# Splitting the routed blocks of a mixture-of-experts layer into three parts, with the padding stored one bin at a time

## The diff under test

The blocks come in three parts instead of two: 24 as before, 13 further full ones, and 54. The tables are made three times: the third is made in blocks 11 to 16. The second part counts full blocks only, as the first does, and so reads no padding; the first load of the third part (block 37) waits for the padding. The 28 stores of padding go out one or two at a time behind the loads of blocks 14 to 36, where before they went out seven ahead of block 16, seven ahead of block 20 and fourteen ahead of block 24.

```diff
+NM = 13
 assert NB <= P and NA * BLK <= EARLY * U * P - NP * (BLK - 1)
-PART_OF = (0, NA)
-NBS = (NA, NB - NA)
+assert (NM - 1) * BLK < N - NA * BLK - NP * (BLK - 1)
+PART_OF = (0, NA, NA + NM)
+NBS = (NA, NM, NB - NA - NM)
...
-GROUPS = [(p, b, min(GB, PART_OF[p] + NBS[p] - b)) for p in range(2) for b in range(PART_OF[p], PART_OF[p] + NBS[p], GB)]
-PADS_BEFORE = (4, 5, 6, 6)
+GROUPS = [(p, b, min(GB, PART_OF[p] + NBS[p] - b)) for p in range(3) for b in range(PART_OF[p], PART_OF[p] + NBS[p], GB)]
+PADS_FROM, PADS_TO = 14, PART_OF[2]
+PADS_DONE = [NP * max(b - PADS_FROM, 0) // (PADS_TO - PADS_FROM) for b in range(PADS_TO + 1)]
...
-                def pad_regions(first):
-                    _, values = nc.values_load_multi_w_load_instructions(
-                        tails[0:1, first:first + NP // 4], engines=[mybir.EngineType.SP], min_val=0, max_val=ROWS - BLK,
...
-                    for k in range(NP // 4):
-                        start = (first + k) * REG
...
+                lot = {}
+
+                def pad_region(k):
+                    if k == 0:
+                        sp.wait_ge(s_tails, 1)
+                    if k % (NP // 4) == 0:
+                        _, lot["starts"] = nc.values_load_multi_w_load_instructions(
+                            tails[0:1, k:k + NP // 4], engines=[mybir.EngineType.SP], min_val=0, max_val=ROWS - BLK,
+                            skip_runtime_bounds_check_because="made on the chip by counting into existing regions")
+                    at = nc.s_assert_within(lot["starts"][k % (NP // 4)], k * REG, k * REG + N,
+                                            skip_runtime_bounds_check_because="a region holds all tokens")
+                    sp.dma_start(rows_d[bass.ds(at, BLK), :].rearrange("(a r) w -> a (r w)", a=16),
+                                 pad_c.ap().rearrange("(a r) w -> a (r w)", a=16)).then_inc(s_pad, 16)
...
-                        if p:
+                        if p == 2:
                             sp.wait_ge(s_pad, 16 * (NP + 1))
...
                         sp.dma_start(xb[:, b % RX, :], rows_d[bass.ds(values[k], BLK), :]).then_inc(s_xb[b % RX], 16)
+                        if b < PADS_TO:
+                            for bin_no in range(PADS_DONE[b], PADS_DONE[b + 1]):
+                                pad_region(bin_no)
 
                 for g in range(len(GROUPS)):
-                    for quarter, at in enumerate(PADS_BEFORE):
-                        if at == g:
-                            if quarter == 0:
-                                sp.wait_ge(s_tails, 1)
-                            pad_regions(quarter * NP // 4)
                     load_group(g)
...
                 def turn_table(p):
+                    if p == 2:
+                        pe.wait_ge(s_tabd, 6)
                     pe.wait_ge(s_spread, p + 1)
...
                     if b == 9:
                         turn_table(1)
+                    if b == 15:
+                        turn_table(2)
...
-                    nc.vector.tensor_scalar(blocks_f[:, 0, :], count[:, :], 1.0 / BLK, (BLK - 1) / (2.0 * BLK) * (1 if p else -1),
+                    nc.vector.tensor_scalar(blocks_f[:, 0, :], count[:, :], 1.0 / BLK, (BLK - 1) / (2.0 * BLK) * (1 if p == 2 else -1),
...
-                def start_second_part():
-                    nc.vector.tensor_scalar(taken[:, :], cum[:, len(SHIFTS) % 2, LEAD - 1:LEAD + NP], float(NA), None, ALU.min
+                def take_blocks(p):
+                    done = 3 * p
+                    nc.vector.tensor_scalar(taken[:, :], cum[:, len(SHIFTS) % 2, LEAD - 1:LEAD + NP], float(NBS[p]), None, ALU.min
...
                     if b == 10:
                         write_tables(1)
+                    if b == 11:
+                        take_blocks(1)
+                    if b == 12:
+                        blocks_of_bins(2)
+                    if b == 13:
+                        ends_of_bins(2)
+                    if b == 14:
+                        bins_of_blocks(2)
+                    if b == 16:
+                        write_tables(2)
```

More of the change, by code:

```diff
@@ L236, in build @@
             "yb_ready"))
-        TBK, UBK, DBK, TABLE = [SA, SB], [PTA, PTB], [XB, W0], [W0, W1]
+        TBK, UBK, DBK, TABLE = [SA, SB], [PTA, PTB], [XB, W0], [W0, W1, W1]
         def runs(s, lo=0, hi=NS - 1):
@@ L311, in _ @@
                     body(s, s // 2, s % 2)
-                def pad_regions(first):
-                    _, values = nc.values_load_multi_w_load_instructions(
-                        tails[0:1, first:first + NP // 4], engines=[mybir.EngineType.SP], min_val=0, max_val=ROWS - BLK,
-                        skip_runtime_bounds_check_because="made on the chip by counting into existing regions")
-                    for k in range(NP // 4):
-                        start = (first + k) * REG
[L320 to L323, removed]
+                lot = {}
[10 more added lines that the diff above has]
+                                 pad_c.ap().rearrange("(a r) w -> a (r w)", a=16)).then_inc(s_pad, 16)
                 def load_group(g):
@@ L976, in write_tables @@
                                             ).then_inc(s_tabd, 1)
-                def start_second_part():
-                    nc.vector.tensor_scalar(taken[:, :], cum[:, len(SHIFTS) % 2, LEAD - 1:LEAD + NP], float(NA), None, ALU.min
+                def take_blocks(p):
+                    done = 3 * p
+                    nc.vector.tensor_scalar(taken[:, :], cum[:, len(SHIFTS) % 2, LEAD - 1:LEAD + NP], float(NBS[p]), None, ALU.min
                                             ).then_inc(s_used, 1)
-                    dve.wait_ge(s_used, 1)
+                    dve.wait_ge(s_used, done + 1)
                     nc.vector.tensor_tensor(used[:, :], taken[:, 1:NP + 1], taken[:, 0:NP], ALU.subtract).then_inc(s_used, 1)
-                    dve.wait_ge(s_used, 2)
-                    dve.wait_ge(s_tabd, 1)
+                    dve.wait_ge(s_used, done + 2)
+                    dve.wait_ge(s_tabd, done + 1)
                     nc.vector.scalar_tensor_tensor(out=first_row[:, 0:NP], in0=used[:, :], scalar=float(BLK),
                                                    in1=first_row[:, 0:NP], op0=ALU.mult, op1=ALU.add).then_inc(s_used, 1)
-                    dve.wait_ge(s_used, 3)
+                    dve.wait_ge(s_used, done + 3)
                 ends = cum[:, len(SHIFTS) % 2, LEAD:LEAD + NP]
@@ L1079, in _ @@
                     body(s, s // 2, s % 2)
-                start_second_part()
+                take_blocks(0)
                 def find_and_select(r):
```

## What the kernel has to compute

```python
x = x + attention(layernorm(x), ctx, ctx, mask, Wq, bq, Wk, bk, Wv, bv, Wo, bo)   # 16 heads of 8
xt = layernorm(x).reshape(8192, 128)
probs = softmax(gelu(xt @ wg1 + bg1) @ wg2)                  # 8 experts
top_vals, top_idx = top_k(probs, 2)
gates = zeros_like(probs).at[arange(8192)[:, None], top_idx].set(top_vals)
h = gelu(einsum('nd,edh->enh', xt, w_in))                    # hidden width 256
o = einsum('enh,ehd->end', h, w_out)
x = x + einsum('ne,end->nd', gates, o)
```

## Where the time went without the edit

| | before |
|---|---|
| median of 3 runs | 608.31 us (607.37 to 609.44) |
| the profiled execution's own time | 604.78 us |
| span of its profile | 602.9 us |
| PE busy | 500.7 us (83%) |
| DVE busy | 474.2 us (79%) |
| ACT busy | 391.1 us (65%) |
| POOL busy | 273.1 us (45%) |
| mean granted TensorE clock | 0.974 |

### One profiled run, no edit

One profiled execution on the slowest core, in us unless ns is written; L12 is line 12 of the kernel. 1 busy time (PEld: TensorE's weight loads), 2 busy tenths in 40 slices (PEclk: granted clock), 3 DMA queues, 4 the chain that ended last, 5 costly groups with the idle time before them and its releaser, 6 DMA issues.

```text
span 602.9 us, 19119 instructions
## 1 busy us (share of the span) xinstructions
PE 500.7 (83%) x6643; PEld 378.7 (63%) x6643; DVE 474.2 (79%) x1587; ACT 391.1 (65%) x723; POOL 273.1 (45%) x451
## 2 busy tenths in 40 slices
PE   2789998888888888888888887873896999999992
PEld 1355654554554555555555555663896999999991
DVE  7689999999999999999999998853663666566661
ACT  2565886776886876867867766752463666566660
POOL 5223126356355365364364343466353545455552
PEclk9999999999999999999999998887998999999997
DMA  4354212222222212211110111424355333333300
GB/s 123 76 173 118 57 21 74 64 66 61 63 65 64 61 53 67 72 54 54 45 53 16 45 38 39 118 91 149 104 168 153 96 108 109 96 105 91 75 20 1
DMA packets 41806, 46.86 MB, mean 78 GB/s; under 512 B 9738, under 2 KB 33555, under 8 KB 41248
## 3 DMA queue, kind: packets, MB, share of 16 engines
q1 hardware_dynamic: 34016, 32.14, 20.1%
q0 software_dynamic: 5984, 12.90, 6.3%
q10 hardware_dynamic: 1712, 0.59, 0.4%
HBM read 28.52 MB, written 18.58 MB: 78 GB/s over the span
## 4 chain that ended last, share of the span: by engine, by line
DVE 35%; PE 30%; issue 16%; SPq 9%; ACT 4%; DMA 2%; another core or an unknown queue 2%; POOL 1%; ACTq 0%; POOLq 0%; DVEq 0%
PE probs_t L569 12%; PE bank L580 12%; DVE smax L829 9%; DVE rden L841 7%; SPq L263 4%; DVE sm L833 3%; DVE rows L851 2%; DVE stat L806 1%; PE scores L560 1%; SPq L322 1%; DVE stat L857 1%; DVE negmask L823 1%; DVE left L898 1%; PE probs_t L407 1%
## 5 line engine op out<-in xcount | busy, mean ns | idle before, releaser
L1285 POOL DMA_INDIRECT out<-yb,token_row x91 | 89.8, 986 | 94.6 <-DVE yb L1144 59.2
L720 ACT ACTIVATE pt<-probs_t 128x1024 f32<-128x1024 f32 x64 | 65.6, 1024 | 84.6 <-PE probs_t L407 53.1
L767 ACT ACTIVATE hb<-probs_t 128x512 f32<-128x512 f32 x91 | 54.4, 598 | 89.7 <-PE probs_t L569 54.2
L569 PE MATMUL probs_t<-xbT,wi 128*128 128x128 f32 x728 | 99.5, 281 | 15.0 <-issue 14.5
L569 PEld LDWEIGHTS probs_t<-xbT,wi 128*128 128x128 f32 x728 | 90.8, 196 | 16.6 <-issue 15.1
L580 PE MATMUL bank<-wo,hb 128*128 x728 | 98.6, 280 | 0.5 <-issue 0.5
L391 PE MATMUL scores<-kx,qT 64*64 64x512 f32 x512 | 69.7, 614 | 28.0 <-DVE sm L833 18.6
L580 PEld LDWEIGHTS bank<-wo,hb 128*128 128x128 f32 x728 | 90.7, 196 | 0.7 <-issue 0.6
L829 DVE TENSOR_REDUCE smax<-scores 128x16 f32<-128x1024 f32 x64 | 77.9, 1217 | 10.0 <-PE scores L397 7.0
L1140 DVE SCALAR_TENSOR_TENSOR part<-bank,gate,xb 128x128 f32<-128x128 f32 x91 | 31.9, 351 | 66.9 <-PE bank L580 34.6
L1248 POOL DMA_INDIRECT routed_rows<-rows,pos x64 | 64.3, 1004 | 37.1 <-DVE pos L924 18.6
(11 more groups left out here) (119 smaller groups left out, 870.1 us busy)
## 6 DMA issues: line engine op xcount, KB each, us to landing
xb<-routed_rows SPq DMA_DIRECT2D x91, 132.5 KB
ctx_in<-ctx_t SPq DMA_DIRECT2D x16, 256.0 KB, 2.8
x_in<-x SPq DMA_DIRECT2D x16, 256.0 KB, 3.5
kx<-kT SPq DMA_DIRECT2D x248, 16.0 KB
routed_rows<-padding_rows SPq DMA_DIRECT2D x29, 132.5 KB
out<-yb,token_row POOLq DMA_INDIRECT x91
mask_in<-mask SPq DMA_DIRECT2D x16, 64.0 KB, 4.4
wi_all<-w_in SPq DMA_DIRECT2D x1, 1024.0 KB, 8.7
```

Of the source, the lines that this page charges most:

```text
L569: last = nc.tensor.matmul(UBK[b % 2][:, (2 * j + c) * BLK:(2 * j + c + 1) * BLK], wi[:, b % RH, j, c * P:(c + 1) * P], xbT[:, b % RH, :], ...
L720: nc.scalar.activation(pt[:, :, :].rearrange("p j q -> p (j q)"), PT2[:, :], ACT.Copy).then_inc(s_ptev, 1)
L1285: nc.gpsimd.indirect_dma_start(out=out, out_offset=bass.IndirectOffsetOnAxis(ap=token_row[:, b % RY:b % RY + 1], axis=0), in_=yb[:, b % RY ...
```

## On the chip

Change in run time: +0.97%.

The changed kernel is slower: 613.41 us (median of 10 runs, 611.25 to 615.15) against 607.0 us for the kernel before (10 runs beside it); ratio 1.0097, 95% interval 1.0074 to 1.012.

The account below looks back on a forecast made before the run. The prediction took TensorE to set the pace where the feed-forward blocks begin. From 608.3 us it took 6.2 (padding wait) and 1.5 (shorter stall) and added 1.7 (third build): 602.3 us, range 598.0 to 606.5.

Parts of the forecast that it names:

- I expect no new stall: Load of block 37, third part: waits for spread stores but goes out ten blocks early, 10 x 1.8 us against about 5.
- Removing the wait for padding: Block 24, start of the second part: TensorE's 4.6 us wait and 1.6 us of slow matmuls go, 6.2 us saved.
- A shorter stall at 412 us: TensorE's 8.96 us stall coinciding with the first seven padding stores: spreading them may save 1.5 us, 0 to 5 possible.
- The third build of tables: Blocks 11 to 16: perhaps 5 us of small VectorE operations plus three transposes, charged 1.7 us because VectorE has slack.
- The rival that the prediction named: Blocks 14 to 36: longer stretch of stores delays engines' issue, another 8.96 us, about 611 us; chance of slower 0.07.

## Looking back

### Why the prediction was wrong

The prediction was 602.3 us (598.0 to 606.5), 0.83 for faster; the kernel took 613.41 us, 1% more than the 607.0 us before.

**The main cause.** The third part starts at block 37, and its groups of four at 37, 41, 45 and so on. Their expert numbers lie 8 bytes behind a multiple of 32 in the table, so that TensorE's load of eight numbers starts unaligned and reaches beyond a 32-byte boundary. At each of twelve groups the blocks fell 0.7 to 1.2 us further behind the kernel before, 10.28 us between block 36 and block 88. (A block's time is that of its last VectorE operation, in the profile after less the profile before.) Up to block 36 the change had won 3.73 us, which leaves a loss of 6.55 us; the medians differ by 6.41. With the third part's numbers put 24 bytes further on in the table, so that they are aligned again, the kernel took 602.98 us, and over these blocks it moved against the kernel before by only 0.07 us. With only TensorE's load aligned and ScalarE's left unaligned it took 604.63 us. The kernel before, with its table shifted by 8 bytes and nothing else changed, took 621.92 us against 607.16.

**The step that failed: "I expect no new stall" behind block 36.** The prediction looked only at the transfers: whether the stores and the load of block 37 would land in time. They did: on SyncE's queue the load waited 1.3 us for the last stores, and TensorE did not wait for it. For everything else from block 37 on the prediction charged nothing. But the size of the middle part sets the addresses from which these blocks' expert numbers are loaded, and that load stands in TensorE's order ahead of its matmuls. Before the change its cost did not show: with aligned groups TensorE is busy for 20.00 of 20 us between 540 and 560 us. After the change it is busy for 18.76 of 20 us there.

**Removing the wait for padding, expected to give 6.2 us.** It gave 6.56: from block 21 to block 24 the kernel after went from 4.92 us behind to 1.64 us ahead. Both parts of the term were right: the wait itself, and the slow matmuls behind it, 1.71 us for eight instead of 0.89.

**A shorter stall at 412 us, expected to give 1.5 us.** It gave nothing. TensorE stood 9.10 us with two single stores ahead of the gap, 8.96 us with a burst of seven. So the burst did not make it that long, and what does stays open; no run took it apart.

**The third build of tables, expected to cost 1.7 us.** Too small: from block 12 to block 18 the kernel after lost 4.11 us (from +0.82 to +4.93). In blocks 11 and 12 it had won 1.42 us, so that it comes to 2.7 us from block 9 to block 21. The two go together by the timelines: the second part's one-hot table shrank from 67 blocks to 13 (1.26 us to 0.36 us on VectorE), and 1.12 us for which TensorE stood behind it fell away; the third part's table brings 1.05 us of it back later. The prediction assumed that VectorE's slack would hide all but 1.7 us. But each block's own VectorE work waits in order behind the one-hot table, and TensorE stood 0.86 us behind that; and its three transposes stand in its own order behind VectorE's `spread_out`, for which it stood 0.79 us. No run left the third build out, so this account rests on the timelines alone.

**The sum without the failed step.** The padding gave 6.6 us, blocks 0 to 9 cost 0.3 us more than before, the third build 2.7 us: together -3.6 us, so about 603.4 us from 607.0; the kernel with aligned loads measured 602.98. The forecast would have held for that kernel, and partly by luck: the 1.5 us that were not won and a build 1.0 us dearer make it 2.5 us too low, and half of this was made up because the kernel before measured 1.3 us less over 10 runs than over the first 3.

**The rival that the prediction named** (the longer stretch of stores delays the engines' issue again in blocks 14 to 36, about 611 us) came near the time for a wrong reason: blocks 19 to 36 ran at 1.89 to 1.90 us each, no slower than before, and the loss of blocks 14 to 18 is that of the third build by the timeline. The main loss began at about 486 us of the span; the last store was issued at about 470 us.

### What to carry to other kernels

When a change moves where a part of the work begins, ask which addresses move with it, above all those of tables that engines load into registers in the middle of their stream. Here a shift of 8 bytes cost about 0.85 us a group, 10 us in all, more than the wait that the change removed; three unused entries ahead of the part put it right, and a first group of another size should, which no run tried. A gap that comes at a fixed beat of blocks, and that the profile puts down to issue, is a reason to look at the program's order for what its records leave out.

### What the runs showed of the hardware

- A register load of eight 4-byte numbers on TensorE cost nothing visible here when they lay within one aligned stretch of 32 bytes, and 0.74 to 0.98 us a group when they started 8 bytes behind a multiple of 32 (the changed kernel, block by block, against the same kernel with aligned loads). A 64-byte boundary is not needed. In the compiled program the table begins 32 bytes behind a multiple of 64, so that in the changed kernel the load of block 37 crosses none of those, and it stepped by 0.96 us; that of block 41 crosses one and stepped by 0.81 us.
- The Trainium skill ("DMA: Bandwidth & Descriptors", section "Latency and other measured facts") puts the floor of a `tensor_load` at about 600 ns. An estimate from that figure: one more such access for each group would cost about 0.6 us, of the same order as the steps. No run here shows one load by itself.
- Whether it is the crossing or the unaligned start that counts is not settled. Loads that start unaligned and cross nothing showed no step (four numbers at block 89 of the changed kernel) and 0.34 us (six numbers at block 88 of the shifted kernel before), but they are shorter too.
- The same unaligned load on ScalarE cost nothing visible here: with TensorE's aligned and ScalarE's not, the time was 604.63 us, against 602.98 us with both aligned (the intervals of the two ratios to the kernel before nearly coincide), and no group made a lasting step.
